# Graph layers on one core: one gathered tile in 56 is instead picked by ScalarE, column by column, from a turned node table on chip

### What is the reference?

```python
def _L0_gnn_ref(x, edge_index, edge_attr, W, b, eps):
    msg = relu(x[src] + edge_attr)
    agg = segment_sum(msg, dst, num_segments=12500)
    return relu(((1.0 + eps) * x + agg) @ W.T + b)

def _L1_gnn_ref(h, e, src, dst, W1, b1, W2, b2):
    m = relu(concatenate([h[src], h[dst], e], axis=1) @ W1 + b1) @ W2 + b2
    return segment_sum(m, dst, num_segments=12500)

x = layernorm(x + _L0_gnn_ref(x, edge_index, edge_attr_64, W, b, eps))
x = layernorm(x + _L1_gnn_ref(x, edge_weight1, src, dst, W1, b1, W2, b2))
```

### Which lines change?

In group 5 of every turn the eighth tile is not gathered. A copy of the table with nodes along the free axis (64 partitions, 12,544 columns) stays on chip: for layer 0 the host passes `x` turned as one more input, for layer 1 each batch computes its columns of `A` turned by two more matmuls and a VectorE copy. The 128 source numbers of a picked tile are made into byte offsets, written to memory and read back into one partition. ScalarE loads them 16 at a time into registers and copies 128 columns of 64x1 into `turned`, spread over the relus of groups 0 to 4 of the turn; TensorE multiplies `turned` with the identity and adds it to the tile's PSUM, and VectorE then copies that tile instead of adding it. The start changes as well: the running sums are cleared by VectorE and ScalarE instead of by two DMAs, and the host passes `dst` in the order in which it lies on chip.

```diff
+CHUNK = 16
+ACT_PICKED = {5: (0, 0, 1, 1, 2, 2, 3, 4)}
...
+        nodes0 = sb("nodes0", [P, COLS])
+        sum0 = nodes0[0:D]
+        tables = (nodes0[D:2 * D], nodes0[0:D])
+        nodes1 = sb("nodes1", [P, COLS])
+        sum1 = nodes1[0:D + 1]
+        pick_off = nodes1[WIN:WIN + 1, :].bitcast(I32)
...
+        turned = sb("turned", [D, PICKS, P])
...
+        def tiles_gathered(u):
+            return TILES - 1 if u in PICKED else TILES
...
+        def pick_columns(eng, copy, picked_here, layer, t, step):
+
+            for u, steps in picked_here.items():
+                for c, at in enumerate(steps):
+                    if at != step:
+                        continue
+                    edges_of = range(c * CHUNK, (c + 1) * CHUNK)
+                    places = [eng.alloc_register(f"place{layer}_{u}_{e}") for e in edges_of]
+                    eng.load(places, pick_off[:, bass.ds(t * P + (SLOTS[u] * TURNS * P + c * CHUNK), CHUNK)])
+                    cols = [tables[layer].bitcast(U8)[
+                        :, bass.ds(eng.snap(place, donate=True, min_val=0, max_val=4 * (N - 1), out_of_modulus=4), 4)
+                    ].bitcast(F32) for place in places]
+                    for col in cols:
+                        eng.lower_ap(col)
+                    for e, col in zip(edges_of, cols):
+                        ins = copy(turned[:, SLOTS[u], e:e + 1], col)
+                    if c + 1 == len(steps):
+                        ins.then_inc(picked[u], 1)
...
-                        gather_group(table, turn_no(pool, k, t), u, TILES)
+                        gather_group(table, turn_no(pool, k, t), u, tiles_gathered(u))
...
-            act.dma_start(sum0.ap().rearrange("p (r c) -> p r c", c=ZERO_COLS),
-                          zeros[0:D, :].unsqueeze(1).to_broadcast([D, COLS // ZERO_COLS, ZERO_COLS])
-                          ).then_inc(sums_cleared, 16)
-            act.dma_start(dst_i[:], dst_v).then_inc(dst_in, 16)
+            act.dma_start(dst_i[:], dst_cols_in).then_inc(dst_in, 16)
...
+            act.dma_start(tables[0][:, 0:N_PAD], xT_in_dram).then_inc(xT_in, 16)
+            act.wait_ge(pick_bytes_made, 1)
+            act.dma_start(pick_dram, pick_bytes[:]).then_inc(pick_bytes_out, 16)
+            act.wait_ge(pick_bytes_out, 16)
+            act.dma_start(pick_off[:, 0:PICKS * TURNS * P], pick_dram.rearrange("r e -> (r e)").unsqueeze(0)
+                          ).then_inc(pick_off_in, 16)
...
+            def copy_column(out, col):
+                return act.activation(out, col, ACT.Copy)
+
             def turn0(k, t, m, own):
                 for u in range(RING):
                     relu(m, u)
+                    pick_columns(act, copy_column, ACT_PICKED, 0, t, u)
...
                     relu(m, u)
+                    pick_columns(act, copy_column, ACT_PICKED, 1, t, u)
...
+            def lift_picked(m, u, lifted):
+
+                pe.wait_ge(picked[u], m)
+                pe.matmul(z_ps[u % 2][:, (TILES - 1) * D:TILES * D], turned[:, SLOTS[u], :], ident[0:D, 0:D],
+                          start=False, stop=True).then_inc(lifted[u], 1)
...
+                for first, end in ((0, BANK_ROWS), (BANK_ROWS, BLK)):
+                    mm = pe.matmul(wide_ps[1][0:D, first * P:end * P], W1AB[:, 0:D], x1T[:, first:end, :],
+                                   start=True, stop=True)
+                mm.then_inc(AT_done, 1)
...
+            def add_up(u):
+                gathered_cols = tiles_gathered(u) * D
+                ins = dve.tensor_tensor(gat[:, u, 0:gathered_cols], z_ps[u % 2][:, 0:gathered_cols],
+                                        gat[:, u, 0:gathered_cols], ALU.add)
+                if u in PICKED:
+                    ins = dve.tensor_copy(gat[:, u, gathered_cols:], z_ps[u % 2][:, gathered_cols:])
+                ins.then_inc(added[u], 1)
...
+                dve.tensor_copy(cols_v(tables[1], s), wide_ps[1][0:D, 0:BATCH].rearrange("k (c p) -> k c p", p=P)
+                                ).then_inc(AT_kept, 1)
```

More of the change, by code:

```diff
@@ L25 @@
 I32 = mybir.dt.int32
+U8 = mybir.dt.uint8
 ALU = mybir.AluOpType
@@ L52 @@
 STEPS = 5
+CHUNK = 16
+ACT_PICKED = {5: (0, 0, 1, 1, 2, 2, 3, 4)}
+PICKED = ACT_PICKED
+SLOTS = {u: i for i, u in enumerate(PICKED)}
+PICKS = len(PICKED)
+assert all(v < u and len(steps) * CHUNK == P for u, steps in PICKED.items() for v in steps)
+assert PICKS * TURNS <= P and COLS >= PICKS * TURNS * P
 assert HALF <= P and N < N_PAD and COLS % ZERO_COLS == 0 and TURNS < 2 ** STEPS and BATCHES <= WIN
@@ L59, in last_user, with build @@
     return (u - 2, m + 1) if u >= 2 else (RING - 1 - (RING - 1 - u) % 2, m)
-def build(nc, x, src, dst, dst_row, ea, ew, W, b, eps, W1, b1, W2, b2, out):
+def build(nc, x, xT_in_dram, src, src_row, dst, dst_cols_in, dst_row, ea, ew, W, b, eps, W1, b1, W2, b2, out):
     ctx = ExitStack()
@@ L79, in build @@
         B_dram = nc.dram_tensor("B_dram", (COLS, D), F32).ap()
+        pick_dram = nc.dram_tensor("pick_dram", (PICKS * TURNS, P), I32).ap()
         x1_dram = nc.dram_tensor("x1_dram", (N_PAD, D), F32).ap()
@@ L115, in build @@
         final_i = sb("final_i", [P, TURNS + 1], I32)
-        sum0 = sb("sum0", [D, COLS])
-        sum1 = sb("sum1", [D + 1, COLS])
+        nodes0 = sb("nodes0", [P, COLS])
[4 more added lines that the diff above has]
+        pick_off = nodes1[WIN:WIN + 1, :].bitcast(I32)
+        pick_src = sb("pick_src", [PICKS * TURNS, P], I32)
+        pick_bytes = sb("pick_bytes", [PICKS * TURNS, P], I32)
+        turned = sb("turned", [D, PICKS, P])
         idx = sb("idx", [P, RING, TILES], I32)
@@ L160, in build @@
         rows_in = sem("rows_in")
+        xT_in = sem("xT_in")
+        pick_src_in = sem("pick_src_in")
+        pick_bytes_made = sem("pick_bytes_made")
+        pick_bytes_out = sem("pick_bytes_out")
+        pick_off_in = sem("pick_off_in")
         dst_in = sem("dst_in")
@@ L189, in build @@
         B_spread = ring_sem("B_spread")
+        picked = ring_sem("picked")
         res_in = sem("res_in")
@@ L207, in build @@
         AB_high_copied = sem("AB_high_copied")
-        dst_v = dst.rearrange("(g p j) -> p g j", p=P, j=TILES)
+        AT_done = sem("AT_done")
+        AT_kept = sem("AT_kept")
         def edges(t, u):
@@ L367, in gather_pass @@
                     for u in range(RING):
-                        gather_group(table, turn_no(pool, k, t), u, TILES)
+                        gather_group(table, turn_no(pool, k, t), u, tiles_gathered(u))
                 m = turn_no(pool, k, TURNS - 1)
                 for u in range(RING - 1):
-                    gather_group(table, m, u, TILES)
+                    gather_group(table, m, u, tiles_gathered(u))
                 gather_group(table, m, RING - 1, LAST_TILES)
@@ L391, in _ @@
             act.dma_start(dst_rows, dst.rearrange("(h p e) -> p h e", h=2, p=HALF)).then_inc(rows_in, 16)
-            act.wait_ge(zeros_made, 1)
-            act.dma_start(sum0.ap().rearrange("p (r c) -> p r c", c=ZERO_COLS),
-                          zeros[0:D, :].unsqueeze(1).to_broadcast([D, COLS // ZERO_COLS, ZERO_COLS])
-                          ).then_inc(sums_cleared, 16)
-            act.dma_start(dst_i[:], dst_v).then_inc(dst_in, 16)
+            act.dma_start(dst_i[:], dst_cols_in).then_inc(dst_in, 16)
+            for u, i in SLOTS.items():
+                act.dma_start(pick_src[i * TURNS:(i + 1) * TURNS, :],
+                              src_row.rearrange("o (t u j p) -> (o t) u j p", u=RING, j=TILES, p=P)[:, u, TILES - 1, :]
+                              ).then_inc(pick_src_in, 16)
             act.dma_start(eps_in[:], eps.to_broadcast([D, 1])).then_inc(weights_in, 16)
@@ L402, in _ @@
             act.dma_start(W1AB[D:D + 1, 0:D], b1).then_inc(weights_in, 16)
+            act.wait_ge(zeros_made, 1)
             act.dma_start(W1AB[D:D + 1, D:2 * D], zeros[0:1, 0:D]).then_inc(weights_in, 16)
@@ L408, in _ @@
             act.dma_start(B_dram[N_PAD:COLS, :], zeros[0:WIN, 0:D]).then_inc(stored, 16)
-            act.dma_start(sum1.ap().rearrange("p (r c) -> p r c", c=ZERO_COLS),
-                          zeros[0:D + 1, :].unsqueeze(1).to_broadcast([D + 1, COLS // ZERO_COLS, ZERO_COLS])
-                          ).then_inc(sums_cleared, 16)
+            for c in range(0, COLS, ZERO_COLS):
+                ins = act.activation(sum1[:, c:c + ZERO_COLS], zeros[0:D + 1, :], ACT.Copy)
+            ins.then_inc(sums_cleared, 1)
             def relu(m, u):
@@ L445, in batch0 @@
                 act.dma_start(batch_v(B_dram, s), AB_b[:, 1]).then_inc(stored, 16)
+            act.wait_ge(xT_in, 16)
+            act.wait_ge(pick_off_in, 16)
             n_pass = passes(act)
@@ L476, in batch1 @@
                 act.dma_start(batch_v(out, s), x1_b[:]).then_inc(stored, 16)
+            act.wait_ge(AT_kept, BATCHES)
             each_turn(act, 1, n_pass, turn1, batch1, window_on)
@@ L516, in lift_attr @@
                 pe.wait_ge(added[v], c)
```

(37 more changed lines are left out.)

### What did one profiled run look like?

One profiled execution on the slowest core, in us unless ns is written; L12 is line 12 of the kernel. 1 busy time (PEld: TensorE's weight loads), 2 busy tenths in 40 slices (PEclk: granted clock), 3 DMA queues, 4 the chain that ended last, 5 costly groups with the idle time before them and its releaser, 6 DMA issues.

```text
span 3986.2 us, 40689 instructions
## 1 busy us (share of the span) xinstructions
PE 2041.6 (51%) x10593; PEld 1713.1 (43%) x10594; DVE 887.8 (22%) x1904; ACT 818.3 (21%) x925; POOL 2952.1 (74%) x3134
## 2 busy tenths in 40 slices
PE   2544444444444444445455555654655555565565
PEld 1323333333333333333355555654545555465454
DVE  2212122122212221222212121222122122212222
ACT  0101011011101110111133232332323333322232
POOL 6777777777777777777577777777777777777775
PEclk9666666666666666566555566565655655655565
DMA  8222222222222222222132222222322322222232
GB/s 139 66 53 62 53 62 62 55 60 62 59 56 62 62 62 53 62 57 67 30 82 69 69 73 69 73 69 69 78 69 69 78 71 72 69 73 73 63 79 55
DMA packets 269079, 265.99 MB, mean 67 GB/s; under 512 B 161939, under 2 KB 172691, under 8 KB 269067
## 3 DMA queue, kind: packets, MB, share of 16 engines
q0 software_dynamic: 100032, 102.63, 13.3%
q1 hardware_dynamic: 128968, 135.74, 12.0%
q10 hardware_dynamic: 40067, 27.49, 2.9%
HBM read 246.21 MB, written 12.87 MB: 65 GB/s over the span
## 4 chain that ended last, share of the span: by engine, by line
POOL 62%; issue 22%; PE 5%; DMA 3%; DVE 2%; ACT 2%; ACTq 2%; DVEq 1%; POOLq 1%; SPq 0%
POOL gat L360 62%; PE z_ps L562 2%; PE sum_ps L501 1%; PE z_ps L508 1%; DMA idx<-in_src 1%; ACTq L397 1%; DMA gat<-A_dram,idx 1%; DMA sum<-zeros 1%; DVE hT L758 1%; ACT L454 1%; ACT attr L454 0%; ACT attr L457 0%; DVE x_b L689 0%; DVE stats L676 0%; POOLq L264 0%
## 5 line engine op out<-in xcount | busy, mean ns | idle before, releaser
L360 POOL DMA_INDIRECT gat<-A_dram,idx x1563 | 1474.8, 944 | 524.0 <-issue 500.9
L360 POOL DMA_INDIRECT gat<-in_x,idx x1563 | 1476.3, 945 | 488.2 <-issue 475.7
L501 PE MATMUL sum_ps<-hot,msg 128*64 128x96 f32 (+1 forms) x6272 | 1009.8, 347 | 1470.0 <-ACT msg L417 1469.9
L501 PEld LDWEIGHTS sum_ps<-hot,msg 128*64 128x64 f32 (+1 forms) x6272 | 908.2, 211 | 1696.3 <-ACT msg L417 1671.4
L417 ACT ACTIVATE msg<-gat 128x512 f32<-128x512 f32 x392 | 244.9, 628 | 2290.4 <-DVE gat L699 1251.3
L562 PE MATMUL z_ps<-B_win,attr 97*128 97x64 f32 x3136 | 581.4, 366 | 197.0 <-ACT attr L457 196.3
L562 PEld LDWEIGHTS z_ps<-B_win,attr 97*128 97x128 f32 x3136 | 568.9, 281 | 211.9 <-issue 187.6
L742 DVE TENSOR_TENSOR gat<-z_ps,gat 128x512 f32<-128x512 f32 x196 | 135.6, 692 | 1246.3 <-DMA gat<-A_dram,idx 1084.8
L647 DVE TENSOR_TENSOR hot<-dst_rel,wide_ps 128x768 f32<-128x768 f32 x392 | 368.8, 947 | 101.8 <-issue 75.8
L699 DVE TENSOR_TENSOR gat<-z_ps,gat 128x512 f32<-128x512 f32 x196 | 135.6, 692 | 1136.9 <-DMA gat<-in_x,idx 1093.6
L517 PE MATMUL z_ps<-attr,ident 128*128 128x512 f32 x392 | 312.0, 904 | 30.4 <-issue 30.3
(11 more groups left out here) (67 smaller groups left out, 424.9 us busy)
## 6 DMA issues: line engine op xcount, KB each, us to landing
attr<-in_dst_row SPq DMA_DIRECT2D x196, 384.0 KB, 3.4
attr<-in_ea SPq DMA_DIRECT2D x196, 256.0 KB, 2.6
gat<-in_x,idx POOLq DMA_INDIRECT x1563
gat<-A_dram,idx POOLq DMA_INDIRECT x1563
idx<-in_src SPq DMA_DIRECT2D x392, 4.0 KB
B_win<-B_dram SPq DMA_DIRECT2D x196, 24.0 KB, 1.7
sum<-zeros ACTq DMA_DIRECT2D x1, 3209.4 KB
sum<-zeros ACTq DMA_DIRECT2D x1, 3160.0 KB
```

Source lines behind the costliest of these rows:

```text
L360: pool.indirect_dma_start(out=gat[:, u, j * D:(j + 1) * D], out_offset=None, in_=table[:, :], in_offset=bass.IndirectOffsetOnAxis(ap=idx[: ...
L501: mm = pe.matmul(sum_ps[u % 2][0:rows, 0:WIN], msg[:, u, j, 0:rows], hot[:, u, j, :], start=(j == 0), stop=(j == TILES - 1))
```

### What were the times without the change?

| what | value |
|---|---|
| median of three runs | 3985.16 us |
| the profiled execution | 3988.05 us, span 3986.2 us |
| GpSimd (POOL) busy | 2952.1 us, 74% of the span |
| TensorE (PE) busy | 2041.6 us, 51% |
| VectorE (DVE) busy | 887.8 us, 22% |
| ScalarE (ACT) busy | 818.3 us, 21%, 925 instructions |
| mean traffic | 67 GB/s |
| chain that ended last | POOL gathers (L360) 62%, issue 22%, PE 5%, DMA 3% |

### Faster or slower?

Change in run time: -1.8%.

The changed kernel took 3913.41 us (median of 4 runs, 3911.53 to 3915.06) against 3985.59 us before (4 runs, 3982.61 to 3987.23): 72.2 us less, a ratio of 0.982 with a 95% interval of 0.9803 to 0.9837. The profiled execution after has a span of 3913.2 us, 73.0 us less than the one before.

A forecast was written before the change was run, and what follows sets the result against it. GpSimd's issuing of gathers was taken to bound both layers, with ScalarE mostly waiting. The sum was 3985 - 70 (slots) - 5 (start) + 5 (layer ends) = 3915 us, range 3902 to 3985 us.

The forecast's parts named there:

- 70 us from the slots: GpSimd, both layers: one gather fewer in each of 56 turns, at a 1.25 us pitch, saves 70 us, all on the path.
- 5 us from the start, because the sums are no longer cleared by DMA: Kernel start: gives back up to the 5.5 us GpSimd waited for the first relu; counted as 5 us saved.
- 5 us lost at the ends of the layers because ScalarE runs late: End of each layer: ScalarE may run some microseconds late, costing say 5 us in all.
- ScalarE keeps up, at 0.2 us a column and 1 us per load of 16 registers, 34 us a turn: ScalarE, layer 1: picking takes 128 x 0.2 + 8 = 34 us, making 59 us of a 69 us turn.
- The batch was priced too low: ScalarE, layer 1: a batch every second turn holds it 10 us, or 5 us per turn.
- 59 us forecast: ScalarE, layer 1: its total work per turn, relus, batches and picking together, within a turn of 69 us.
- A lag of ScalarE fits the ring's slack of six groups: Inside a turn: ScalarE's lag fits the slack of six groups that the ring gives.
- The way to slower: 0.40 us a column, 59 us of picking a turn, about 4340 us: Layer 1: at this column cost ScalarE's turn is 84 us, 14 us over, for 28 turns; chance of slower 0.19.

### Why was the prediction right?

The forecast was 3915 us and the kernel took 3913.41 us. The main cause is the issue slot of GpSimd: 56 indirect gathers fewer, at a pitch of 1.25 us (0.945 us and 0.30 us of issue), are 70 us, and these gathers are what the kernel waits for. Shown: with the 56 gathers alone put back, and everything else of the change kept, the kernel took 3986.79 us, 73.4 us more and the same as before the change (ratio 1.0006, 0.9996 to 1.0016). With the slots still saved but the same 1.84 MB moved by another queue it took 3915.0 us. So it is neither the traffic nor the rearranged start that brings it.

- *70 us from the slots.* Right: layer 0 lost 28 slots, worth 35 us, and became 38.2 us shorter; layer 1 lost as many and became 34.6 us shorter.
- *5 us from the start, because the sums are no longer cleared by DMA.* Right in the trace: GpSimd's 5.46 us wait for the first relu is gone, and its first gather starts 1.0 us earlier; in the profiled execution some 3 us of it went in gathers longer by 2 ns, in two other runs with the same start they didn't. The start as a whole became faster: the issue that followed the load of `dst` on ScalarE's queue took 42.30 us before and 0.44 us after, and VectorE, which had waited 25.2 us for the clearing load, waits for none; which of the two counted more was not tried.
- *5 us lost at the ends of the layers because ScalarE runs late.* Not there: the gap between the layers is 29.8 us in both traces, the tail 21.1 and 20.9 us, and layer 1 gave back 34.6 us of its 35 us. This term and the start's cancelled in the forecast, so that it came within 2 us is partly luck.
- *ScalarE keeps up, at 0.2 us a column and 1 us per load of 16 registers, 34 us a turn.* Right in kind, too high by twice: the copies and the idle time ahead of them came to (707.4 + 210.3) / 56 = 16.4 us a turn. One copy lasts 187 ns in the profile, but the next one starts 0.093 us after it, so 16 copies take 1.57 to 1.59 us; a lone 128x7 instruction of 0.30 us says little about a row of copies. The Trainium skill, "Perfetto Trace Analysis", section "Optimizing Scalar/DVE Operations", puts ScalarE's overhead per instruction on SBUF at some 93 ns, with a profiled latency of about twice that. The trace agrees, with its 0.093 us and 187 ns. A load of 16 registers did take 1.02 us, as estimated, but it runs beside the copies or the relu ahead of it, so that with the address work 0.35 to 1.04 us show. The batch was priced too low: its 10 us are one wait in it, while in the trace before each of 13 batches of layer 1 kept ScalarE from its turns for 16.2 us, or 8 us a turn instead of 5. In all that makes, as an estimate, 20 + 16 + 8 = 44 us of a turn of 69 us, against 59 us forecast.
- *A lag of ScalarE fits the ring's slack of six groups.* It did in this change, but the ring isn't what sets the slack in layer 1. There the source numbers queue behind transfers that wait for ScalarE's and TensorE's work on nearby groups, and GpSimd had been waiting some 1.5 us after nearly every batch before the change. After the change, at a batch near 2600 us, the turn's first copy starts at 2609.42 us, while the part of ScalarE's work that this chain needs was done by 2603.25 us. With every copy made twice, layer 0 was no longer at all, but layer 1 lost 42.5 us and the kernel took 3955.8 us. Most of that lies behind batches, where ScalarE's branch at the head of its turn had become some 2.4 us longer; in the longest wait, of 8.43 us, the picked tile itself was late.
- *The way to slower: 0.40 us a column, 59 us of picking a turn, about 4340 us.* Its 14 us over, 28 times, on 3915 us are 4307 us, so the sum doesn't come out as written. The case exists: with every copy made four times, 32 chunks at (2834.6 + 520.4) us / 1792 = 1.87 us are 60 us of picking a turn, ScalarE set the pace (58% of the chain that ended last) and the kernel took 5229.46 us. So this much picking costs far more than adding up busy times says: layer 0, which the step left out, lost 433 us and layer 1 796 us.

### What carries over to other kernels?

Where one engine issues without a pause, count its issue slots: a piece of work moved to an engine that waits is worth the slots it frees, as long as that engine stays out of the chain that ends last, and neither the bytes nor the busy time of the other engine tell that. Price many tiny instructions by the pitch of a row of them, not by the duration of one. Slack isn't the depth of the ring: follow what the in-order queues that feed the busy engine wait for, above all after the rare long stage, and keep the new work behind the instructions that this chain needs. Unrolled copies also lengthen the loop's code, and that had a price of its own here: 2.4 us a turn when the copies were doubled.

### What did the runs show of the hardware?

With every column copy made twice, and so the code of ScalarE's turn about doubled (15,278 instructions in the run instead of 8,110), its way back to the top of a layer 1 turn became longer by 2.5 us (a wait of 67.0 us in 27 turns became 133.5 us), though no engine was awaited there; with the copies made four times it grew no more (132.7 us). The time lies in the branch at the head of the turn: 0.27 to 0.29 us after the change, 2.4 to 3.4 us with the copies twice, 2.4 to 3.1 us with four. With the copies twice or four times, a packet of 8 KB on the instruction queue starts within that branch in all 27 turns, after the change in none. That queue (packets, MB, share), after the change and with the copies twice:

```profile
q14 instruction: 12, 0.10, 0.0%
```

```profile
q14 instruction: 285, 2.33, 0.2%
```

The Trainium skill, "Runtime: NRT & Kernel Launch", section "Instruction fetch mechanics", says that when a taken branch goes to code that the engine doesn't hold, that code must be fetched by DMA before execution goes on. The packets agree with it.

The issue behind the load of `dst` took 42.30 us while that load was cut into 32-byte pieces (eight numbers per group and partition), with the 3,160 KB clearing load ahead of both; with `dst` in the order in which it lies on chip, and no clearing load, the issue behind it took 0.44 us. The queue's packets fell from 40,067 to 13,180. The two weren't taken apart.
